# Folding butterfly stages into block-diagonal matrices on TensorE, in a two-layer transformer kernel

## The chip, the cores and the metric

The kernel runs on one core of a Trainium2 chip, as one program for its engines: TensorE (PE; weight loads are shown apart as PEld), VectorE (DVE), ScalarE (ACT), GpSimd (POOL) and SyncE (SP), which issues most transfers. Each engine works through its own instructions in order and waits on semaphores for the others. The metric is the device time of one execution in microseconds.

## What is computed

Eight sequences of 1024 tokens and 256 features pass through two layers. Layer 0 is causal attention with 16 heads plus a mixture of eight experts (one per token); layer 1 is an attention with a per-token metric, not causal, plus a feed-forward part whose two weight matrices are each followed or preceded by a butterfly transform of 10 stages on the 1024 hidden features:

```python
def butterfly(y, weights, dim):
    for stage in range(weights.shape[0]):
        s = 2 ** stage
        nb = dim // (2 * s)
        yr = y.reshape(*lead, nb, 2, s)
        a, b = yr[..., 0, :], yr[..., 1, :]
        w = weights[stage].reshape(nb, s, 2, 2)
        na = w[..., 0, 0] * a + w[..., 0, 1] * b
        nb2 = w[..., 1, 0] * a + w[..., 1, 1] * b
        y = jnp.stack([na, nb2], axis=-2).reshape(*lead, dim)
    return y
...
# layer 1: gelu(butterfly(x @ W_exp + b_exp, up) + up_bias),
#          then butterfly(., down) @ W_con + b_con + down_bias
```

Stage s pairs the hidden features i and i + 2^s. A transform is linear and doesn't depend on the tokens, so the kernel applies the up transform to W_exp and b_exp, and the transposed down transform to W_con, once, on the chip. Everything after that uses the finished matrices.

## The kernel before

**Order of the work.** `stages()` (L484) writes eight streams of stages, each with a due time in periods: `second` (scores, exponentials, products with the values), `first` (row maxima of the next head group), `ahead` (query and key inputs of the group after that), `chain` (normalisation, router, output projection), `bulk` and `metric` (feed-forward, experts and metric of layer 1), `tiles` (experts of the first blocks, and combinations) and `butterfly`. A period is one group of four heads of one sequence in one layer: 64 in all, four per block of (layer, sequence), 48 score matmuls in a layer 0 period. The first two blocks (periods 0 to 7) are layer 0, then the layers alternate. `Desk.run` (L444) deals the streams into one list. It keeps a modelled clock for each engine, takes the TensorE stage with the earliest due time whose inputs are ready, and places a stage of another engine when that engine is at most `BACKLOG` behind TensorE, or when `now` is over `LATE` = 0.12 periods past its due time (L463 and L464). `now` is the latest due time of a score or max that was placed (L479). Where no TensorE stage is ready it takes the stage that will be ready soonest (L473), with `due` left as the loop above set it. Each engine's program then walks this list and emits its own part, so the list fixes the order on every engine, SP's transfers included.

**Butterflies.** `butterfly_stages()` (L182) gives 20 steps k, ten for up and ten for down, due from -0.9 to 3.8. A step has two halves and three lanes (`FLY_LANES`, L580): rows 0 to 127 of the matrix on GpSimd, rows 128 to 255 on VectorE, and for the up chain the one-row bias, a lane of its own, on VectorE. A lane of a half is four multiplies into the temporary `hid` and two additions back (L1510 to L1516 and L1644 to L1650), all of 128x256 elements or 1x256. The hidden features lie along the free axis, so the factors are the same for every partition; `fly_load` (L756) spreads one stage's 4 x 512 factors over all partitions, 1 MB, into `metric` or `wcon` by turns, and SP waits for step k (L837 to L847) before it loads step k + 2. Up works in `wexp` and `bias_row`; between the chains `bias_turn` (L1040) turns the bias into a column and `con_load` (L848) brings W_con transposed into `normT`, where down works. `con_turn` (L1045) then turns the result into `wcon` with 16 transposes. `normT`, `hid` and `metric` are used by the layer 1 stages from block 2 on, whose `ln_turn` needs `con_turn`.

**The opening.** VectorE computes the statistics of block 0 (L1223), the variance (L1229), the normalisation (L1241); TensorE turns it (L923), forms query and key inputs (L971) and the router's logits (L942); ScalarE, VectorE (L1432) and GpSimd (L1581, L1583) split those inputs in three bfloat16 parts; SP spreads them into `qstack` and `kstack` (L793, L794); then come the maxima (TensorE L912, VectorE L1191) and the first score (L880). The first lane of VectorE waits for all the later weights (`weights_rest`) before it starts (L1504), and it stands in this list ahead of the variance. GpSimd's `ln_bias` (L1595) waits for the same.

## Time and profile before

| | us |
|---|---|
| median of 3 runs (4497.14 to 4499.3) | 4497.3 |
| the profiled execution | 4504.37 |
| its span, first to last instruction | 4502.6 |
| TensorE matmul busy, share of the span | 4063.8, 90% |
| VectorE busy | 3112.3, 69% |
| ScalarE busy | 2327.8, 52% |
| GpSimd busy | 961.6, 21% |

The durations below come from the profiled execution alone. An engine is busy while an instruction of it runs; waiting, branching and issuing of transfers don't count. PEclk is the granted TensorE clock as a share of full speed. A row such as `L1191 DVE ... x124 | 81.6, 681 | 21.3 <-PE max L915` gives line, engine, operation, count, busy us in total, mean ns of one, and the idle time ahead of them with what ended it.

### The profile page before, as it was taken

The numbers are of one execution on the slowest core, as the hardware profiler recorded it, in microseconds if no ns is written. First come the engines' busy times: TensorE is split into PE (matmuls) and PEld (weight loads), VectorE is DVE, ScalarE is ACT, GpSimd is POOL, SyncE is SP. The second block draws the span as 40 slices with busy tenths as digits, with TensorE's granted clock in tenths as the row PEclk, the third lists the DMA queues.
The fourth block names the chain that finished last, engine by engine and source line by source line (L and its number), as shares of the span: only waits on it lengthen the run. The fifth ranks groups of instructions, "written<-read, shape, count | busy, mean of one in ns | idle before, by whom it ended". The sixth has DMA issues, their size and how long they took to land.

```text
span 4502.6 us, 60574 instructions
## 1 busy us (share of the span) xinstructions
PE 4063.8 (90%) x21688; PEld 1886.1 (42%) x21688; DVE 3112.3 (69%) x6463; ACT 2327.8 (52%) x4381; POOL 961.6 (21%) x1075
## 2 busy tenths in 40 slices
PE   3666889999899989999999999999899999999997
PEld 2223345434444345443454344443354434444442
DVE  5998747766577765776676765777657765776773
ACT  0213445555455654556445654556545564465665
POOL 5457311111211122110221112110221112211100
PEclk9758899999999999999999999999999999999999
DMA  5434424234221333223222342213432232221210
GB/s 157 88 88 117 81 62 70 39 74 95 43 29 36 76 83 51 40 44 71 68 39 47 61 86 52 29 42 70 83 51 39 45 71 68 39 48 15 32 22 10
DMA packets 161646, 265.88 MB, mean 59 GB/s; under 512 B 32194, under 2 KB 83650, under 8 KB 157635
## 3 DMA queue, kind: packets, MB, share of 16 engines
q1 hardware_dynamic: 155202, 245.22, 28.5%
q0 software_dynamic: 6144, 16.79, 1.5%
q8 instruction: 173, 2.83, 0.3%
q14 instruction: 127, 1.03, 0.1%
HBM read 114.85 MB, written 44.83 MB: 35 GB/s over the span
## 4 chain that ended last, share of the span: by engine, by line
PE 66%; DVE 13%; DMA 7%; issue 5%; ACT 3%; SPq 3%; POOL 3%; POOLq 0%; DVEq 0%; ACTq 0%
PE pv L899 15%; PE score L880 13%; PE max L912 12%; DVE maxes L1191 4%; PE fill L1036 4%; PE fill L971 4%; PE fill L1026 4%; DVE hid L1512 3%; PE fill L1016 2%; PE fill L1000 2%; PE fill L1008 2%; DMA moved<-sorted_y,place 2%; PE fill L960 2%; ACT prob L1073 2%; PE fill L933 2%
## 5 line engine op out<-in xcount | busy, mean ns | idle before, releaser
L1073 ACT ACTIVATE prob<-score 128x512 f32<-128x512 f32 (+3 forms) x3584 | 1842.9, 552 | 1517.5 <-PE score L880 1499.8
L1191 DVE TENSOR_REDUCE maxes<-max 128x1 f32<-128x512 f32 (+3 forms) x3584 | 2050.3, 626 | 600.9 <-PE max L912 403.8
L912 PE MATMUL max<-kstack,qstack 96*128 96x512 bf16 (+3 forms) x3584 | 1157.9, 369 | 169.9 <-DVE maxes L1191 155.2
L880 PE MATMUL score<-qstack,kstack 99*128 99x512 bf16 (+3 forms) x3584 | 1203.7, 367 | 54.4 <-ACT prob L1073 41.5
L899 PE MATMUL pv<-prob,values 128*17 128x512 f32 (+3 forms) x7168 | 893.4, 571 | 34.6 <-POOL prob L1567 32.9
L880 PEld LDWEIGHTS score<-qstack,kstack 99*128 99x128 bf16 x3584 | 331.6, 99 | 864.2 <-ACT prob L1073 597.8
L912 PEld LDWEIGHTS max<-kstack,qstack 96*128 96x128 bf16 x3584 | 347.9, 99 | 705.6 <-DVE maxes L1191 443.8
L1567 POOL TENSOR_SCALAR_AFFINE_SELECT prob<-prob 128x512 f32<-128x512 f32 x256 | 166.6, 651 | 998.4 <-ACT prob L1073 998.3
L1581 POOL TENSOR_SCALAR part<-rest 128x512 bf16<-128x512 f32 x128 | 79.8, 624 | 880.1 <-DVE rest L1432 874.5
L899 PEld LDWEIGHTS pv<-prob,values 128*17 128x17 f32 x7168 | 120.3, 96 | 336.1 <-issue 251.4
L1036 PE MATMUL fill<-wcon,hid 128*128 128x256 f32 x1024 | 260.9, 384 | 0.0
L1026 PE MATMUL fill<-normT,wexp 128*128 128x256 f32 x1024 | 258.5, 385 | 0.4 <-DVE rest L1420 0.3
L1577 POOL TENSOR_TENSOR rest<-rest,part 128x512 f32<-128x512 f32 x64 | 74.0, 1156 | 756.1 <-DVE part L1439 756.1
L915 PE MATMUL max<-causal,ident_bf 128*128 128x128 bf16 x1024 | 232.6, 231 | 0.0
L1036 PEld LDWEIGHTS fill<-wcon,hid 128*128 128x128 f32 x1024 | 193.7, 192 | 48.8 <-issue 9.5
L1026 PEld LDWEIGHTS fill<-normT,wexp 128*128 128x128 f32 x1024 | 192.2, 192 | 44.5 <-issue 4.9
L960 PE MATMUL fill<-w_tile,xT_tile 128*128 128x256 f32 x480 | 143.7, 427 | 14.8 <-DVE tok L1449 13.4
L1583 POOL TENSOR_TENSOR part<-rest,part 128x512 bf16<-128x512 f32 x128 | 148.6, 1161 | 10.7
L971 PE MATMUL fill<-srcT,w0qk 128*128 128x512 f32 x256 | 144.7, 656 | 6.3 <-DVE tok L1449 4.5
L1008 PE MATMUL fill<-normT,wm 128*128 128x512 f32 x256 | 128.6, 629 | 5.8 <-DVE y_tile L1401 4.1
L971 PE MATMUL fill<-srcT,w1qk 128*128 128x512 f32 x256 | 128.9, 597 | 0.2 <-DVE hid L1491 0.2
L915 PEld LDWEIGHTS max<-causal,ident_bf 128*128 128x128 bf16 x1024 | 104.4, 102 | 53.6 <-issue 9.0
(174 smaller groups left out, 3581.4 us busy)
## 6 DMA issues: line engine op xcount, KB each, us to landing
qstack<-part SPq DMA_DIRECT2D x384, 128.0 KB, 6.5
kstack<-part SPq DMA_DIRECT2D x384, 128.0 KB, 7.0
w_tile<-in_expert_w SPq DMA_DIRECT2D x120, 384.0 KB, 3.1
x_tile<-sorted_x SPq DMA_DIRECT2D x120, 128.0 KB, 3.1
sorted_y<-y_tile SPq DMA_DIRECT2D x120, 128.0 KB, 1.7
acc<-in_x SPq DMA_DIRECT2D x8, 1024.0 KB, 5.5
x_scratch<-acc SPq DMA_DIRECT2D x32, 256.0 KB, 2.1
acc<-x_scratch SPq DMA_DIRECT2D x8, 1024.0 KB, 4.8
```

The source lines that it names most:

```text
L880: pe.matmul(c.score[n_score % N_SCORE][:, c0:HALF], c.kstack[slot][0:SROWS + MROWS, j, kt * P:(kt + 1) * P], c.qstack[slot][0:SROWS + MROW ...
L899: m = pe.matmul(c.pv[32 * j:32 * j + VC, c0:HALF], c.values[bi % 2][:, kt, QH * quad + j, :], c.prob[o.rank["score", (n, hq, kt, 3)] // QH ...
L912: m = pe.matmul(bank[:, 0:width], c.qstack[slot][0:SROWS, j, t * P:(t + 1) * P], c.kstack[slot][0:SROWS, j, half * HALF:half * HALF + widt ...
L915: m = pe.matmul(bank[:, width - P:width], c.ident_bf[:], c.causal[:], start=False, stop=True)
L960: m = pe.matmul(bank[:, 0:D], c.xT_tile[:, k, :], c.w_tile[:, k, :], start=(k == 0), stop=(k == KC - 1))
L971: m = pe.matmul(bank[:], c.wqk[L][:, i, quad, :], c.srcT[bi % 2][:, i, half * HALF:(half + 1) * HALF], start=(i == 0), stop=last)
L1008: m = pe.matmul(bank[:], c.wm1[:, i, mt * P:(mt + 1) * P], c.normT[:, i, half * HALF:(half + 1) * HALF], start=(i == 0), stop=last)
L1026: m = pe.matmul(bank[:, i * QUARTER:(i + 1) * QUARTER], c.wexp[:, k, (2 * hp + i) * P:(2 * hp + i + 1) * P], c.normT[:, k, q * QUARTER:(q ...
L1036: m = pe.matmul(bank[:, half * D:(half + 1) * D], c.ffn_hidden()[:, ht, half * P:(half + 1) * P], c.wcon[:, ht, :], start=(ht == 0), stop= ...
L1073: act.activation(c.prob[step_ % 2][:, j, c0:HALF], c.score[n_score % N_SCORE][:, c0:HALF], ACT.Exp, scale=SCALE).then_inc(s["act_exp"], 1)
L1191: dve.tensor_reduce(c.maxes[n % 2][:, half, j, t:t + 1], c.max[n_max % N_MAX][:, 0:width], AX, ALU.max, negate=True).then_inc(s["dve_max"], 1)
L1567: pool.affine_select(out=view, in_=view, compare_op=ALU.is_ge, fill=0.0, base=0, pattern=[[0, QH], [1, P]], channel_multiplier=-1).then_in ...
```

## The change

The hidden features are split as 8 tiles of 128. A stage below 2^7 pairs features inside a tile: the seven low stages of a chain together are a block-diagonal matrix of eight blocks of 128x128. These are built from eight identities in `normT` (up in `normT[:, 0]` on VectorE, down in `normT[:, 1]` on GpSimd), side by side, with the former lanes of four multiplies and two additions, and TensorE multiplies the blocks into the weights (`fold`). The three high stages pair whole tiles; the weights lie with the hidden feature on the partition, so a factor is one number per partition: ScalarE multiplies with it as `scale`, VectorE multiplies and adds (`high`). The down chain takes its high stages first, on `wcon`, and then the fold; the up chain folds first, on a transposed W_exp that is loaded into `metric` (`up_load`), then takes the high stages, and `up_turn` transposes the result into `wexp`. The bias goes through the same matrix as a column per tile (`fold_bias`) and small operations for its high stages (`high_bias`). Loads are one half of a stage, 512 KB, into one buffer for each chain; each half is loaded again when its half of the stage before is done. W_con, the high factors and biases are loaded ahead of the other weights under `weights_fly`; `weights_rest` has the others.

The chains are two streams, up due from 0.0 to 4.5 and down from 0.0 to 4.0. `Desk.run` starts `now` at -2.0, holds `fly`, `high` and `bcon` stages back while they are due more than `EARLY` = 0.15 periods after `now`, and sets `due` in the branch that takes the soonest stage. The diff, cut:

```diff
-def butterfly_stages():
-    out = []
-    for k in range(2 * STAGES):
-        if k == STAGES:
-            out += [("bias_turn", ()), ("con_load", ())]
-        out += [("fly", (k, half, tile)) for half in range(2) for tile in range(3 if k < STAGES else 2)]
-    return out + [("con_turn", (hp,)) for hp in range(4)] + [("bm1", ())]
...
+LOW, HIGH = 7, STAGES - 7
+UP, DOWN = 0, 1
+
+
+def up_stages():
+    out = [("bcon", ())] + [("high", (DOWN, st, g)) for st in range(HIGH) for g in range(2)]
+    out += [("fly", (UP, k, half)) for k in range(LOW) for half in range(2)]
+    out += [("fold_bias", ()), ("high_bias", ()), ("up_load", ())] + [("fold", (UP, b2)) for b2 in range(4)]
+    out += [("high", (UP, st, g)) for st in range(HIGH) for g in range(2)]
+    return out + [("up_turn", (hp,)) for hp in range(4)] + [("bm1", ())]
+
+
+def down_stages():
+    return [("fly", (DOWN, k, half)) for k in range(LOW) for half in range(2)] + [("fold", (DOWN, b2)) for b2 in range(4)]
...
-    if kind == "fly" and args[0] >= STAGES:
-        return [("con_load", ())]
-    if kind == "con_turn":
-        return [("fly", (2 * STAGES - 1, 1, 0)), ("fly", (2 * STAGES - 1, 1, 1))]
+    if kind in ("fold_bias", "up_load"):
+        return [("fly", (UP, LOW - 1, 1))]
+    if kind == "fold":
+        return [("up_load", ())] if a == UP else [("fly", (DOWN, LOW - 1, 1)), ("high", (DOWN, HIGH - 1, 1))]
+    if kind == "high":
+        if args[1:] == (0, 0):
+            return [("fold", (UP, 3)), ("high_bias", ())] if a == UP else []
+        return [("high", (a, args[1], 0) if args[2] else (a, args[1] - 1, 1))]
+    if kind == "up_turn":
+        return [("high", (UP, HIGH - 1, 1)), ("fold", (DOWN, 3))]
...
+        now = -2.0
...
+                    if kind in ("fly", "high", "bcon") and due > now + self.EARLY:
+                        later = min(later, (due, k)) if later else (due, k)
+                        continue
                     if t <= self.clock["pe"] + 0.1 and (self.clock[engine] <= self.clock["pe"] + self.BACKLOG
                                                         or now > due + self.LATE):
                         best = (-99.0, k, t)
...
+            elif soon is None:
+                due, k = later
+                self.put(k, self.begin(k))
+                continue
             else:
                 t, k = soon
+                due = self.streams[k][self.at[k]][0]
                 self.clock["pe"] = max(self.clock["pe"], t)
...
-    butterfly = spread(butterfly_stages(), -0.9, 3.8)
-    return Desk((second, first, ahead, chain, bulk, metric, tiles, butterfly)).run()
...
+    up, down = spread(up_stages(), 0.0, UP_END), spread(down_stages(), 0.0, DOWN_END)
+    return Desk((second, first, ahead, chain, bulk, metric, tiles, up, down)).run()
+
+
+M_END, Q_END, UP_END, DOWN_END = 0.88, 0.35, 4.5, 4.0
...
-    def fly_load(k):
-        which, stage = ("up", k) if k < STAGES else ("down", 2 * STAGES - 1 - k)
-        sp.dma_start(c.fly_w[k % 2], a[which][stage].rearrange("(o c) j -> o c j", o=1).to_broadcast(
-            (P, 4, FH // 2))).then_inc(s[f"fly_in{k % 2}"], 16)
+    def fly_load(chain, k, half):
+
+        src = a["up"][k] if chain == UP else a["down"][LOW - 1 - k]
+        sp.dma_start(c.fly_w[chain][:, half], src[:, half * QUARTER:(half + 1) * QUARTER].rearrange(
+            "(o c) j -> o c j", o=1).to_broadcast((P, 4, QUARTER))).then_inc(s[f"fly_{('up', 'down')[chain]}{half}"], 16)
...
-    sp.dma_start(c.bcon[:], bcast(a["b_con"], D)).then_inc(s["weights_rest"], 16)
-    fly_load(0)
-    fly_load(1)
+    sp.dma_start(c.dbias, bcast(a["down_bias"], D)).then_inc(s["weights_fly"], 16)
+    sp.dma_start(c.bcon[:], bcast(a["b_con"], D)).then_inc(s["weights_fly"], 16)
+    for dst, src in ((c.wcon, a["wcon"]), (c.high_w, a["high"]), (c.bexp, a["b_exp"])):
+        sp.dma_start(dst[:], src).then_inc(s["weights_fly"], 16)
+    for half in range(2):
+        fly_load(UP, 0, half)
+        fly_load(DOWN, 0, half)
...
+        elif kind == "fly" and args[1] < LOW - 1:
+            chain, k, half = args
+            made = f"{FLY_LANES[chain]}_fly"
+            sp.wait_ge(s[made], o.after(made, "fly", chain, k, half))
+            fly_load(chain, k + 1, half)
+        elif kind == "up_load":
+            sp.wait_ge(s["dve_fly"], o.after("dve_fly", "fly", UP, LOW - 1, 1))
+            sp.dma_start(c.up, a["wexpT"]).then_inc(s["up_in"], 16)
...
+        elif kind == "fold_bias":
+            pe.wait_ge(s["weights_fly"], 16 * FLY_WEIGHTS)
+            pe.wait_ge(s["dve_fly"], o.after("dve_fly", "fly", UP, LOW - 1, 1))
             for ht in range(HT):
-                m = pe.transpose(bank[:, ht:ht + 1], c.bias_row[0:1, ht * P:(ht + 1) * P], c.ident[0:1, 0:1])
+                m = pe.matmul(bank[:, ht:ht + 1], c.fly_rows[UP][:, ht * P:(ht + 1) * P], c.bexp[:, ht:ht + 1],
+                              start=True, stop=True)
             m.then_inc(s["pe_fill"], 1)
-        elif kind == "con_turn":
+        elif kind == "fold":
+            chain, b2 = args
+            if b2 == 0 and chain == UP:
+                pe.wait_ge(s["dve_fly"], o.after("dve_fly", "fly", UP, LOW - 1, 1))
+                pe.wait_ge(s["up_in"], 16)
+            elif b2 == 0:
+                pe.wait_ge(s["pool_fly"], o.after("pool_fly", "fly", DOWN, LOW - 1, 1))
+                pe.wait_ge(s["dve_high"], o.after("dve_high", "high", DOWN, HIGH - 1, 1))
+            rows = (c.up, c.wcon)[chain]
+            for k in range(2):
+                ht = 2 * b2 + k
+                m = pe.matmul(bank[:, k * D:(k + 1) * D], c.fly_rows[chain][:, ht * P:(ht + 1) * P], rows[:, ht, :],
+                              start=True, stop=True)
+            m.then_inc(s["pe_fill"], 1)
+        elif kind == "up_turn":
...
+                pe.wait_ge(s["dve_high"], o.after("dve_high", "high", UP, HIGH - 1, 1))
...
+                m = pe.transpose(bank[:, k * P:(k + 1) * P], c.up[:, 2 * hp + k // 2, (k % 2) * P:(k % 2 + 1) * P], c.ident[:])
             m.then_inc(s["pe_fill"], 1)
...
+        elif kind == "high":
+            chain, st, g = args
+            if chain == UP:
+                act.wait_ge(s["act_fill"], o.after("act_fill", "fold", UP, 3))
+            else:
+                act.wait_ge(s["weights_fly"], 16 * FLY_WEIGHTS)
+                act.wait_ge(s["dve_bcon"], 1)
+            if o.before("dve_high", 1, "high", *args):
+                act.wait_ge(s["dve_high"], o.before("dve_high", 1, "high", *args))
+            for k, (x, y, f) in enumerate(high_pairs(c, chain, st, g)):
+                t = c.fly_t[0].rearrange("p (k d) -> p k d", k=4)
+                act.activation(t[:, 2 * k, :], y, ACT.Identity, scale=f[1])
+                m = act.activation(t[:, 2 * k + 1, :], x, ACT.Identity, scale=f[2])
+            m.then_inc(s["act_high"], 1)
...
+def butterfly(c, chain, k, half):
+
+    z = 2 ** (k if chain == UP else LOW - 1 - k)
+    y = c.fly_rows[chain].rearrange("p (n a s) -> p n a s", a=2, s=z)
+    n = y.shape[1]
+    ns = slice(half * n // 2, (half + 1) * n // 2)
+    t = c.fly_t[chain].rearrange("p (i n s) -> p i n s", i=4, s=z)
+    wt = c.fly_w[chain][:, half].rearrange("p i (n s) -> p i n s", s=z)
+    return y[:, ns, 0], y[:, ns, 1], t, wt
+
+
+
...
+FLY_MATRIX = ((0, 1, 2, 3), (0, 2, 1, 3))
+
+
+def high_pairs(c, chain, st, g):
+
+    rows = (c.up, c.wcon)[chain]
+    m = st if chain == UP else HIGH - 1 - st
+    out = []
+    for k in (2 * g, 2 * g + 1):
+        x = k // 2 ** m * 2 ** (m + 1) + k % 2 ** m
+        out.append((rows[:, x, :], rows[:, x + 2 ** m, :], [c.high_w[:, chain, m, r, k:k + 1] for r in FLY_MATRIX[chain]]))
+    return out
...
+        elif kind == "bcon":
+            dve.wait_ge(s["weights_fly"], 16 * FLY_WEIGHTS)
+            dve.tensor_tensor(c.bcon[:], c.bcon[:], c.dbias, ALU.add).then_inc(s["dve_bcon"], 1)
+        elif kind == "fly" and args[0] == UP:
+            _, k, half = args
+            if (k, half) == (0, 0):
+                dve.wait_ge(s["dve_bcon"], 1)
+                dve.tensor_copy(c.fly_rows[UP].rearrange("p (h n) -> p h n", h=HT), c.ident[:].rearrange(
+                    "p (o n) -> p o n", o=1).to_broadcast((P, HT, P))).then_inc(s["dve_start"], 1)
+                dve.wait_ge(s["dve_start"], 1)
+                if o.so_far("dve_high", at):
+                    dve.wait_ge(s["dve_high"], o.so_far("dve_high", at))
+            dve.wait_ge(s[f"fly_up{half}"], 16 * (k + 1))
+            va, vb, t, wt = butterfly(c, UP, k, half)
             if fly_n:
                 dve.wait_ge(s["dve_fly"], fly_n)
             for r, src in enumerate((va, vb, va, vb)):
-                m = dve.tensor_tensor(t[0:p, r], src, wt[0:p, fly_matrix(k)[r]], ALU.mult)
+                m = dve.tensor_tensor(t[:, r], src, wt[:, FLY_MATRIX[UP][r]], ALU.mult)
             m.then_inc(s["dve_fly"], 1)
...
+        elif kind == "high":
+            chain, st, g = args
+            dve.wait_ge(s["act_high"], o.after("act_high", "high", *args))
+            for k, (x, y, f) in enumerate(high_pairs(c, chain, st, g)):
+                t = c.fly_t[0].rearrange("p (k d) -> p k d", k=4)
+                dve.scalar_tensor_tensor(out=x, in0=x, scalar=f[0], in1=t[:, 2 * k, :], op0=ALU.mult, op1=ALU.add)
+                m = dve.scalar_tensor_tensor(out=y, in0=y, scalar=f[3], in1=t[:, 2 * k + 1, :], op0=ALU.mult, op1=ALU.add)
+            m.then_inc(s["dve_high"], 1)
...
+        elif kind == "high_bias":
+            had = o.before("dve_high", 2 * HIGH + 1, "high_bias")
+            dve.wait_ge(s["dve_fill"], o.after("dve_fill", "fold_bias"))
+            dve.wait_ge(s["dve_fly"], fly_n)
+            for m in range(HIGH):
+                y = c.bexp[:].rearrange("p (n a s) -> p n a s", a=2, s=2 ** m)
...
+                for r in range(4):
+                    x = dve.tensor_tensor(t[:, r], y[:, :, r % 2], wt[:, r], ALU.mult)
+                x.then_inc(s["dve_high"], 1)
+                dve.wait_ge(s["dve_high"], had + 2 * m + 1)
+                dve.tensor_tensor(y[:, :, 0], t[:, 0], t[:, 1], ALU.add)
+                dve.tensor_tensor(y[:, :, 1], t[:, 2], t[:, 3], ALU.add).then_inc(s["dve_high"], 1)
+            dve.wait_ge(s["dve_high"], had + 2 * HIGH)
+            dve.wait_ge(s["weights_rest"], 16 * REST_WEIGHTS)
+            dve.tensor_tensor(c.bexp[:], c.bexp[:], c.upb[:], ALU.add).then_inc(s["dve_high"], 1)
...
+        elif kind == "fly" and args[0] == DOWN:
+            _, k, half = args
+            if (k, half) == (0, 0):
+                eye = c.fly_rows[DOWN].rearrange("p (h n) -> p h n", h=HT)
+                pool.memset(eye, 0.0).then_inc(s["pool_start"], 1)
+                pool.wait_ge(s["pool_start"], 1)
+                pool.affine_select(out=eye, in_=eye, compare_op=ALU.not_equal, fill=1.0, base=0, pattern=[[0, HT], [-1, P]],
+                                   channel_multiplier=1).then_inc(s["pool_start"], 1)
+                pool.wait_ge(s["pool_start"], 2)
+            pool.wait_ge(s[f"fly_down{half}"], 16 * (k + 1))
+            va, vb, t, wt = butterfly(c, DOWN, k, half)
```

## Rows read from the trace of the kernel before

**Rows 1.** The page: busy time by engine; TensorE's busy tenths in 40 slices.

```profile
PE 4063.8 (90%) x21688; PEld 1886.1 (42%) x21688; DVE 3112.3 (69%) x6463; ACT 2327.8 (52%) x4381; POOL 961.6 (21%) x1075
PE   3666889999899989999999999999899999999997
```

**Rows 2.** Chain of waits, 140 to 150 us: start, us, what.

```profile
145.87 1.03 PE score L880 x2
```

**Rows 3.** Stretches: length, busy PE, PEld, DVE, ACT, POOL (instructions), PEclk, DMA share, GB/s.

```profile
0.00:145.86 145.86, 62.19 (x203) 34.47 (x203) 96.74 (x216) 8.65 (x14) 72.98 (x106) 0.95 0.52 140
145.86:232.70 86.84, 55.58 (x249) 20.30 (x249) 83.95 (x160) 23.68 (x52) 45.42 (x55) 0.66 0.35 84
232.70:373.05 140.35, 89.51 (x388) 42.52 (x387) 120.67 (x239) 27.78 (x61) 79.30 (x92) 0.65 0.33 89
373.05:444.00 70.95, 49.64 (x262) 20.64 (x260) 63.04 (x112) 25.57 (x58) 53.69 (x69) 0.82 0.47 121
444.00:505.20 61.20, 50.95 (x271) 20.37 (x269) 52.46 (x98) 27.29 (x60) 34.82 (x43) 0.78 0.43 94
505.20:562.00 56.80, 47.84 (x302) 24.39 (x302) 33.80 (x73) 26.45 (x59) 15.47 (x19) 0.94 0.43 87
1577.90:1628.40 50.50, 47.07 (x290) 23.42 (x291) 34.22 (x82) 26.79 (x59) 10.10 (x14) 0.97 0.40 82
```

**Rows 4.** The same stretches, instructions on tile hid alone.

```profile
0.00:145.86 145.86, 0.00 (x0) 0.00 (x0) 45.59 (x71) 0.00 (x0) 34.45 (x42) 0.95 0.52 140
145.86:232.70 86.84, 0.00 (x0) 0.00 (x0) 51.73 (x86) 0.00 (x0) 35.36 (x42) 0.66 0.35 84
232.70:373.05 140.35, 0.00 (x0) 0.00 (x0) 71.95 (x114) 0.00 (x0) 56.51 (x70) 0.65 0.33 89
373.05:444.00 70.95, 0.00 (x0) 0.00 (x0) 38.31 (x54) 0.00 (x0) 44.85 (x57) 0.82 0.47 121
444.00:505.20 61.20, 0.00 (x0) 0.00 (x0) 26.82 (x36) 0.00 (x0) 24.71 (x30) 0.78 0.43 94
```

**Rows 5.** Groups by line and shape, VectorE to 505 us.

```profile
L1512 DVE TENSOR_TENSOR hid<-normT,metric 1x256 f32<-1x256 f32 x40 | 26.6, 718 | 0.1
```

**Rows 6.** Timeline of the opening: start, us, engine, instruction, idle before it.

```profile
15.67 2.37 DVE L1223 BATCH_NORM_STATS2 stats<-acc 128x6 f32<-128x256 f32 x7
35.84 0.43 DVE L1505 TENSOR_TENSOR bcon<-bcon,normT 128x256 f32<-128x256 f32 x1 [17.81 <-DMA bm<-in_bm]
36.19 3.59 DVE L1512 TENSOR_TENSOR hid<-wexp,metric 128x256 f32<-128x256 f32 x4
41.43 0.63 DVE L1229 BATCH_NORM_AGGREGATE mv<-stats 128x2 f32<-128x6 f32 x8
47.00 1.43 DVE L1512 TENSOR_TENSOR hid<-wexp,metric 128x256 f32<-128x256 f32 x4
54.58 4.63 POOL L1595 TENSOR_TENSOR acc<-acc,b0o 128x2048 f32<-128x2048 f32 x1 [1.52 <-DVE tok L1241]
68.22 0.74 DVE L1432 SCALAR_TENSOR_TENSOR rest<-fill,b0qk,part 128x512 f32<-128x512 f32 x1
69.01 3.78 PE L971 MATMUL fill<-srcT,w0qk 128*128 128x512 f32 x4 [0.97 <-DVE rest L1432]
78.53 0.74 DVE L1432 SCALAR_TENSOR_TENSOR rest<-fill,b0qk,part 128x512 f32<-128x512 f32 x1
85.49 0.71 SPq L793 DMA_DIRECT2D qstack<-part  x1
```

**Rows 7.** Groups by line, whole span: VectorE's L1409, ScalarE's L1113.

```profile
L1409 DVE SCALAR_TENSOR_TENSOR acc<-moved,gates,acc 128x256 f32<-128x256 f32 x64 | 36.8, 615 | 64.5 <-DMA moved<-sorted_y,place 64.5
L1113 ACT COPY xT_tile<-fill 128x256 f32<-128x256 f32 x120 | 44.9, 374 | 71.3 <-PE fill L954 71.1
```

**Rows 8.** The page's groups: TensorE's float32 matmuls of the expansion.

```profile
L1026 PE MATMUL fill<-normT,wexp 128*128 128x256 f32 x1024 | 258.5, 385 | 0.4 <-DVE rest L1420 0.3
```

**Rows 9.** Transfers of the first 500 us: issue, KB each, us to landing.

```profile
metric<-in_up SPq DMA_DIRECT2D x5, 1024.0 KB, 5.0
```

170 lines of the change are left out of this document (62 added, 108 removed).

## The prediction

> **What bounds the kernel now.** I read the page first, for where the engines are full, then the busy time by period, then the butterflies alone, then the order of the start. On the page TensorE is busy for 90% of the span, but not evenly: its slices stand at 3 and 6 over the first four of 40 and at 8 or 9 almost everywhere from the fifth on [rows 1]. So nearly all that can be won without touching TensorE's own work lies in the first 510 us.
>
> The program is a row of 64 head groups, which I call periods. Period 0 opens at 145.87, with the first score matmul that the chain of waits shows [rows 2], and I cut the others at their first score. In periods 0 to 3 VectorE is busy 83.95 of 86.84 us, 120.67 of 140.35, 63.04 of 70.95 and 52.46 of 61.20, while TensorE idles for 31, 51, 21 and 10 us [rows 3]. VectorE sets the pace there. In period 4, which holds no butterfly, the picture turns: VectorE 33.80 of 56.80. A late period of the same layer, at 1577.90, takes 50.50 with TensorE at 47.07. The granted clock goes along: 0.65 to 0.82 in periods 0 to 3, a mix of its two levels (1.2 GHz is 0.5, 2.4 GHz is 1.0) where TensorE keeps stopping, 0.97 in the late one.
>
> The operations on the tile `hid`, which up to here are the butterflies alone, take 234.4 us and 361 instructions of VectorE, 195.9 us and 241 of GpSimd: 45.6, 51.7, 72.0, 38.3 and 26.8 us of VectorE in the opening and the four periods [rows 4]. What VectorE does there for the rest of the kernel is the difference: 51.1, 32.2, 48.7, 24.7 and 25.6 us. A notable part of the butterflies is the bias: one row of one partition costs VectorE 26.6 us in one half of its multiplies, 718 ns for one of them [rows 5], as much as 128 rows do.
>
> **The change part by part.** *Butterflies removed.* 360 VectorE and 240 GpSimd instructions go, 234.4 and 195.9 us.
>
> *Low stages added.* 7 stages x 2 halves x 6 instructions of 128x256 = 84 on VectorE (up) and 84 on GpSimd (down). At the mean of the rows, 234.4 / 361 = 0.65 us, VectorE pays 55 us; GpSimd at 195.9 / 241 = 0.81 pays 68. Ends: four of these took 1.43 us (0.36 each) at 47.00 and 3.59 us (0.90 each) at 36.19, when GpSimd multiplied at the same time [rows 6]; so 30 to 76 us. I take 0.65, because GpSimd's own share falls to a third, yet runs in the same periods.
>
> The pair of prices has a rule behind it. The Trainium skill, "SBUF — State Buffer", section "Who interferes with whom", says that a VectorE instruction with two SBUF inputs contends with a GpSimd instruction that reads SBUF, one blocking the other for its whole length. It speaks against this change, since low stages and high stages on VectorE have two such inputs while GpSimd runs the other chain. The trace agrees in the 0.36 beside the 0.90. By the rule at its worst, with every one of the 84 at 0.90, the sum below would lose 21 us; GpSimd runs butterflies for 68 of some 300 us, so I don't take that.
>
> *High stages added.* 3 stages x 2 groups x 2 chains = 12 steps, each four ScalarE multiplies and then four VectorE `scalar_tensor_tensor`. The nearest VectorE row is the expert combination of the same form and size, 615 ns; the nearest ScalarE row a copy of 128x256, 374 ns [rows 7]. That is 48 x 0.615 = 30 us of VectorE and 48 x 0.374 = 18 us of ScalarE, which is busy below half of these periods and hides its part. But VectorE waits in order for ScalarE's four: 4 x 0.374 = 1.5 us a step, with the maxima of the row reductions (and so TensorE's max banks) queued behind it. Ends 0, where ScalarE runs ahead, and 12 x 1.5 = 18; I take 9, half way, as no row is nearer to one end.
>
> *Bias and small work.* The identity copy of 128x1024 is four times a 128x256 operation at 0.36 us, 1.5 us. The 19 tiny bias operations take 1.5 us at the rate of L1229, eight small ones in 0.63 us [rows 6]; with a wait between each pair I take 3. VectorE in all: 55 + 30 + 9 + 5 = 99 in place of 234 us.
>
> *TensorE.* 16 fold matmuls of float32 128x256 are 32 instructions; the same form runs 1024 times in 258.5 us of busy time [rows 8], so 8 us, and 12 if each took its 385 ns alone; the 8 columns for the bias I put at 2 us; 16 transposes stay, on the other matrix. I take 10 us, on the path, since TensorE is close to full by then.
>
> *Loads.* 20 loads of 1 MB become 28 of half a megabyte, 5.0 us to land today [rows 9]. Each is issued by SP after a wait for the half before it, so the `stack`, tile and store transfers queue behind these waits. The wait is for work laid out in the same order, and a half's next turn comes two turns later; by the due times (below) that is over 20 us. I cost it at 0, with 24 x 1 us as the other end if order and time drift apart.
>
> *Due times.* Before, the butterflies are due from -0.9, so they run in the opening; after, from 0.0 to 4.5, and a new rule holds them back until 0.15 of a period ahead. Dealing the chain by its planned costs, I place 6 high steps and 2 low halves in period 0, about 5 low halves in each of 1 and 2, 2 halves, the folds and 3 high steps in 3, 3 high steps in 4.
>
> **The opening.** VectorE idles 17.81 us for the last small weight load in front of its first butterfly, and the variance of block 0 (L1229) waits behind that until 41.43 [rows 6]. The statistics end at 18.04. After, the variance can follow there: 41.4 - 18.0 = 23.4 us, and every link behind it moves along. The next delay: the second half of the score inputs leaves TensorE at 72.8 (69.01 + 3.78), but VectorE is in butterflies and takes it only at 78.53, and the stack's first transfer goes out at 85.49 [rows 6]. Without these I estimate 0.7 us each for the turns of ScalarE and VectorE (L1432 takes 0.74) and 2 for GpSimd's two operations, so a stack that goes out at 76.3, 9 us sooner. Then 2 us of butterflies before the normalisation at 50.1. Sum 34 us; ends 23 (the first alone) and 40. GpSimd's addition to `acc`, which still waits for the weights, could come in between: weights at 35.8 plus 4.6 is 40.4, while GpSimd takes the first half of the score inputs after 68.2 + 0.7 today, so after 43.5 with 25.4 us less; it is clear of that.
>
> **Periods 0 to 4.** VectorE's rest of the kernel plus its share of the new work:
> period 0: 32.2 + 1.5 + 6 x 2.46 + 4.5 + 2 x 3.9 = 61, I take 65;
> period 1: 48.7 + 5 x 3.9 = 68, I take 72;
> period 2: 24.7 + 5 x 3.9 = 44, I take 50;
> period 3: 25.6 + 8 + 3 x 2.46 + 3 + 2.5 = 46, I take 55 with the folds.
> The 4 to 6 us on top are what periods 0 to 3 leave between VectorE's busy time and their length today (3, 20, 8 and 9 us). TensorE's floor lies below: busy time times granted clock is 37, 58, 41 and 40 us [rows 3]. Period 4, which does four expert tiles with no butterfly, takes 56.8, so 50 to 65 is what such a period is worth. Sum 242 in place of 359.3: 117 us. Period 4 gets its 3 high steps beside 23 us of VectorE's idle time, and 3 us for the rest: +3.
> Total: 34 + 117 - 3 = 148 us off the profiled run of 4504.4, which is 4356; the median of the runs is 7 us below the profiled one, so 4350.
>
> **The planner.** One edit reaches every later period: where the planner finds TensorE idle it now sets `due` to the item's own (in the branch at L473), before it kept that of the last stream looked at. From period 9 on this last stream is the tiles', with its next item some periods ahead, so `now` ran ahead and the test for lateness (L464) passed always: vector and scalar work was placed as soon as it was ready. After, it also has to find its engine free, or be 0.12 of a period late. No row shows that order in the later periods. What can be won or lost is TensorE's idle time, 3.4 us in the period at 1577.90 and 9 in period 4 [rows 3], which was planned with a true `now`. I take 0, with 30 us either way.
>
> **The rivals.**
> Forecast, chance 0.70: VectorE's early load falls by more than half and periods 0 to 3 shrink to 242 us. 4350, own range 4300 to 4400.
> Less, 0.13: the handover between ScalarE and VectorE costs its full 18 us, every low instruction 0.90, the waits on SP 24, and the up chain is late for the first normalisation that needs it. For it: VectorE is in order and the chain of 12 handovers is serial. Against: 23 us of idle VectorE in period 4, and half a period of slack. 4350 + 9 + 21 + 24 + 16 = 4420.
> More, 0.10: periods 0 to 3 reach TensorE's floor (176 us) as the clock comes back to the 0.97 of the late period, and the opening wins 40. 4350 - 66 - 6 = 4278.
> Slower, 0.05: the planner's new order starves TensorE in all of the 56 periods from 8 on, because normalisation and router chains run late. It decides from 148 / 56 = 2.6 us a period; at 4 us it gives 4350 + 224 = 4574. Against: TensorE idles 3.4 us in the period at 1577.90, so the loss would have to double it.
> No effect, 0.02: the early stretch is bound by transfers of the tiles and not by VectorE. Against: TensorE waits there for the maxima. 4490.
>
> **How the numbers follow.** The predicted time is the forecast's, 4350. The range leaves out the slower and the no-effect case and the far ends of the others: 4275 to 4425. Faster by over 0.2% (9 us, about what a measurement of this kernel can tell from no change) has 0.93, the first three cases; within 0.2% 0.02; slower 0.05.
>
> **What would show it.** Right: the first score comes near 111 us, the variance at 18; VectorE's work on `hid` and `normT` near 90 us; periods 0 to 3 end near 355 with TensorE's slices there at 7 to 9 and the clock above 0.9; later periods keep their 50 to 87 us. Wrong: VectorE idles before the high steps for ScalarE by over 2 us each; SP or VectorE waits for the `up` loads; the gain of the first 510 us comes back as TensorE idle time behind period 8.

## The result, and the profile after

The changed kernel takes 4394.5 us (median of 4, 4391.8 to 4397.9) beside 4498.3 for the kernel before: ratio 0.9767, interval 0.9754 to 0.9779. It is faster, as forecast, and slower than the 4350 us of the forecast by 44. The profiled execution took 4397.9 us, its span is 4396.2.

The page of the changed kernel, busy time by engine and TensorE's busy tenths with its clock, answers to [rows 1]:

```profile
PE 4036.5 (92%) x21728; PEld 1894.8 (43%) x21728; DVE 2955.8 (67%) x6255; ACT 2351.4 (53%) x4437; POOL 830.8 (19%) x921
PE   5788999989999899998899989999889998999997
PEclk8799999999999999999999999999999999999999
```

VectorE lost 156 us and GpSimd 131, and TensorE's early slices, 3 6 6 6 before, stand at 5 7 8 8.

The stretches of the changed kernel, opening and periods 0 to 4, with the columns of [rows 3]:

```profile
0.00:107.30 107.30, 61.31 (x219) 35.27 (x219) 57.68 (x158) 9.52 (x16) 43.06 (x70) 0.86 0.67 177
107.30:178.50 71.20, 54.44 (x280) 26.13 (x280) 57.58 (x117) 34.18 (x79) 33.74 (x39) 0.74 0.43 93
178.50:255.70 77.20, 58.39 (x314) 27.78 (x315) 56.54 (x138) 25.37 (x56) 36.41 (x47) 0.86 0.53 135
255.70:315.10 59.40, 47.70 (x290) 20.49 (x291) 49.18 (x119) 25.97 (x57) 26.14 (x37) 0.94 0.55 133
315.10:368.50 53.40, 48.25 (x301) 24.10 (x300) 38.11 (x86) 38.69 (x89) 12.38 (x17) 0.94 0.38 67
368.50:411.10 42.60, 39.46 (x267) 16.25 (x267) 31.83 (x72) 25.53 (x56) 12.52 (x16) 1.00 0.43 69
```

The opening went from 145.9 to 107.3 us, periods 0 to 3 from 359.3 to 261.2. Period 4 looks like a further gain, 42.6 in place of 56.8, but TensorE runs 267 matmuls in it where 302 ran before [rows 3]: work was moved out, and period 6 takes 103.3 where 81.8 stood. From the start of period 4 to that of period 8 the two kernels agree, 266.3 and 265.8 us. So the account is read at period 8:

| start of, us | before | after | gain so far | forecast |
|---|---|---|---|---|
| period 0 | 145.9 | 107.3 | 38.6 | 34 |
| period 4 | 505.2 | 368.5 | 136.7 | 151 |
| period 8 | 771.5 | 634.3 | 137.2 | 148 |
| end of span | 4502.6 | 4396.2 | 106.4 | 148 |

The early part gave 137 of its 148 us. From period 8 to the end the kernel before takes 3731.1 us and the changed one 3761.9: 30.8 us are given back where nothing of the butterflies is left. Of one cycle of eight late periods, 28 to 35, first the kernel before and then the changed one (length, busy PE, PEld, DVE, ACT, POOL, clock, DMA share, GB/s):

```profile
2103.30:2628.70 525.40, 497.03 (x2708) 232.39 (x2709) 360.58 (x763) 290.50 (x548) 93.55 (x99) 0.97 0.31 56
```

```profile
1962.00:2494.60 532.60, 497.03 (x2709) 233.72 (x2708) 361.05 (x763) 290.69 (x548) 94.09 (x99) 0.96 0.30 55
```

The same work on every engine, and 7 us more between the pieces. It is no odd one out: the cycles of eight from period 12 to 59 lose 2.8 to 13.5 us each, while periods 8 to 11 gain 10.4. TensorE's waits in that cycle, before and then after (line waited for: us in total, times, longest):

```profile
PE max L912 <- DVE maxes L1191: 15.2, 21, 4.3
PE score L880 <- ACT prob L1073: 4.0, 7, 1.2
```

```profile
PE max L933 <- DVE maxes L1250: 23.7, 30, 8.0
PE score L901 <- ACT prob L1106: 1.7, 4, 0.6
```

TensorE waits 8.5 us longer for VectorE's maxima, in longer single waits. VectorE is not busier; the maxima stand behind other work in its order.

What the butterflies cost now, groups by line and shape on VectorE and ScalarE to 480 us, with the idle time before them:

```profile
L1575 DVE TENSOR_TENSOR hid<-normT,metric 128x256 f32<-128x256 f32 x56 | 29.2, 580 | 0.1
L1578 DVE TENSOR_TENSOR normT<-hid 128x256 f32<-128x256 f32 x14 | 7.9, 567 | 0.5
L1579 DVE TENSOR_TENSOR normT<-hid 128x256 f32<-128x256 f32 x14 | 7.2, 516 | 0.0
L1586 DVE SCALAR_TENSOR_TENSOR wcon<-wcon,high_w,hid 128x256 f32<-128x256 f32 x12 | 9.2, 764 | 6.2 <-ACT hid L1191 6.2
L1587 DVE SCALAR_TENSOR_TENSOR wcon<-wcon,high_w,hid 128x256 f32<-128x256 f32 x12 | 8.4, 698 | 0.0
L1587 DVE SCALAR_TENSOR_TENSOR metric<-metric,high_w,hid 128x256 f32<-128x256 f32 x12 | 6.5, 540 | 0.0
L1586 DVE SCALAR_TENSOR_TENSOR metric<-metric,high_w,hid 128x256 f32<-128x256 f32 x12 | 5.8, 480 | 3.8 <-ACT hid L1191 3.8
L1190 ACT ACTIVATE hid<-metric,high_w 128x256 f32<-128x256 f32 x12 | 6.1, 506 | 0.8 <-DVE metric L1587 0.8
```

Low stages 44.3 us (forecast 55), VectorE's part of the high stages 29.9 (30), its waits for ScalarE 10.0 (9). ScalarE's four groups are alike, 24.1 us in all where 18 was put down.

### The profile page after: what moved, and what is told of

It reads as the page before. It is cut to its first block, busy times and chain, and to the rows that moved or that the text cites. A ratio compares the mean times of both kernels' runs of the same rounds, so it can differ in the third digit from the quotient of the medians.

```text
span 4396.2 us, 60337 instructions
## 1 busy us (share of the span) xinstructions
PE 4036.5 (92%) x21728; PEld 1894.8 (43%) x21728; DVE 2955.8 (67%) x6255; ACT 2351.4 (53%) x4437; POOL 830.8 (19%) x921
## 4 chain that ended last, share of the span: by engine, by line
PE 70%; DVE 10%; DMA 7%; issue 5%; POOL 3%; SPq 3%; ACT 2%; POOLq 0%; DVEq 0%; ACTq 0%
PE pv L920 15%; PE score L901 14%; PE max L933 12%; PE fill L1055 5%; DVE maxes L1250 5%; PE fill L992 4%; PE fill L1045 4%; PE fill L1021 2%; PE fill L1029 2%; PE fill L981 2%; PE fill L1037 2%; ACT prob L1106 2%; DMA moved<-sorted_y,place 2%; DMA x_tile<-sorted_x 1%; PE fill L1000 1%
## 5 line engine op out<-in xcount | busy, mean ns | idle before, releaser
L933 PE MATMUL max<-kstack,qstack 96*128 96x512 bf16 (+3 forms) x3584 | 1140.2, 365 | 194.1 <-DVE maxes L1250 178.7
L920 PE MATMUL pv<-prob,values 128*17 128x512 f32 (+3 forms) x7168 | 882.4, 565 | 33.4 <-POOL prob L1658 31.2
L1055 PE MATMUL fill<-wcon,hid 128*128 128x256 f32 x1024 | 272.0, 398 | 0.0
L1055 PEld LDWEIGHTS fill<-wcon,hid 128*128 128x128 f32 x1024 | 201.8, 199 | 50.2 <-issue 10.2
L1674 POOL TENSOR_TENSOR part<-rest,part 128x512 bf16<-128x512 f32 x128 | 148.6, 1161 | 10.7
```

Of the source, the lines that this page charges most:

```text
L920: m = pe.matmul(c.pv[32 * j:32 * j + VC, c0:HALF], c.values[bi % 2][:, kt, QH * quad + j, :], c.prob[o.rank["score", (n, hq, kt, 3)] // QH ...
L933: m = pe.matmul(bank[:, 0:width], c.qstack[slot][0:SROWS, j, t * P:(t + 1) * P], c.kstack[slot][0:SROWS, j, half * HALF:half * HALF + widt ...
L1055: m = pe.matmul(bank[:, half * D:(half + 1) * D], c.ffn_hidden()[:, ht, half * P:(half + 1) * P], c.wcon[:, ht, :], start=(ht == 0), stop= ...
```

## The experiments

In each, "period 8 to the end" is the span's end less the first score of period 8, as in the table above. All ratios are to the kernel before, measured beside. The diffs are cut to the lines that matter.

### The planner's line alone, both ways

The changed kernel without the line:

```diff
                 t, k = soon
-                due = self.streams[k][self.at[k]][0]
```

> The changed kernel with one line of it undone: where the planner takes the soonest stage, due is again left as the loop set it. Theory A: this line alone costs the later periods their time. Periods 12, 20, 28, 36, 44 and 52 go back from 58 to 60 us to the 49 to 51 of before, the first 630 us stay as in the changed kernel within 10 us, and the time is 4394 - 41 = 4353, 4340 to 4368. Theory B: the later loss comes from the changed start (other loads, other phase), not from that line: 4394, within 8.

Measured: 4365.9 us, ratio 0.9704 (0.9688 to 0.972). Period 8 to the end takes 3730.1 us: Theory A held, the loss is gone with that line. The start differs too: the first score comes at 182.1 us, yet period 4 starts at 368.2, as in the changed kernel with its 368.5.

The kernel before with that line added, and nothing else of the change:

```diff
                 t, k = soon
+                due = self.streams[k][self.at[k]][0]
```

> The kernel before with that one line alone added. Theory A: the later periods lose what the changed kernel lost between its periods 12 and 56, some 40 us, so 4538, 4520 to 4555, with periods 12, 20 and 28 near 59 us. Theory B: no loss, 4498 within 8.

Measured: 4520.0 us, ratio 1.0043 (1.0026 to 1.006). The loss shows without any new butterfly, though smaller than the 40 us expected: period 8 to the end takes 3754.2 us, 23 more than before, and the start is 6 us shorter.

### The lateness test always true, throughout and from period 8

> The changed kernel with the planner's test of lateness always true: vector, scalar and transfer stages are placed as soon as their inputs are ready, in all periods, and due stays the item's own. Theory A (holding these stages back while their engine is behind costs TensorE waits for the maxima): the stretch from period 8 to the end takes 3725 to 3735 us, as where the old line kept the test true by accident, in place of 3762. With the first 630 us as in the changed kernel that is 4363, 4350 to 4380. Theory B: it is the old line's mixture that helped and not the early placing: from period 8 on 3755 or more, 4385 to 4410.

```diff
-                                                        or now > due + self.LATE):
+                                                        or True):
```

Measured: 4391.3 us, ratio 0.9769 (0.9753 to 0.9785). The total missed, the split did not: period 8 to the end takes 3728.6 us, as Theory A has it, while the first score slips to 141.2 and period 8 starts 18 us later than in the changed kernel. So the same test helps the opening and costs later. The next run keeps both good halves:

```diff
-                                                        or now > due + self.LATE):
+                                                        or now > due + self.LATE or now >= 8.0):
```

> The changed kernel, whose planner goes by the new due line until its clock stands at 8 periods, and from there on takes the lateness test as always true (as the stale due had it in the kernel before, from about period 9). Nothing is left out. Theory A (the opening's gain and the later loss are separate things: the gain of 150 us up to period 5 is that of the work removed, the later loss is the order the planner writes with the new due): the first score and period 8 stand where the changed kernel has them (near 105 and 634 us), from period 8 to the end it takes 3728 to 3732 us as in the two runs with an old order instead of 3762, so 4358 to 4368 us. Rival B (the later loss is a debt of the opening, work that was put off and must be made up): period 8 to the end stays near 3760 us and the time near 4394.

Measured: 4364.6 us, ratio 0.9696 (0.9682 to 0.9709), inside Theory A's range. First score 107.4, period 8 at 630.2, from there 3736.0 us. Rival B falls: nothing is owed from the opening. TensorE's waits over periods 28 to 35 of this run:

```profile
PE max L933 <- DVE maxes L1250: 16.4, 21, 4.8
PE score L901 <- ACT prob L1106: 4.7, 8, 1.2
```

Both lines are back near those of the kernel before, and the cycle takes 524.0 us. It has the lowest median of all kernels here, 1.4 us below the one without the line, which is within what a run scatters.

Over all kernels the split is clean. Period 8 to the end: 3754 to 3766 us for every one that goes by the true due time there, 3726 to 3736 for every one with the stale due or with a test that always passes. The lists that the planner writes say the same. Worked out with `stages()` of each kernel, from the first score of period 8 on the list is one and the same, item for item, for the kernel before, the changed kernel without the line and the retimed kernel below, whatever butterflies they hold. The kernel before with the line added has, from period 5 on, the list of the changed kernel but for some items of periods 13 and 29. So the later loss is the order in that list, and nothing of the new stages themselves.

### Retiming without the new stages

The kernel before, its own butterflies due from 0.0 to 4.5 and held back as in the change:

```diff
-    butterfly = spread(butterfly_stages(), -0.9, 3.8)
+    butterfly = spread(butterfly_stages(), 0.0, 4.5)
```

> The kernel before with its own butterflies due from 0.0 to 4.5 and held back until 0.15 of a period ahead, and nothing else. Theory C: the opening gains by the due times alone: the first score comes at 107 to 112 in place of 146. The 46 us of VectorE's butterflies that stood there go into periods 0 to 3, so the total is 4498 - 38 + 46 = 4506, 4485 to 4525. Theory D: the opening gains because the new loads come first or because the work is less: first score at 140 to 146, total near 4498.

Measured: 4510.7 us, ratio 1.0025 (1.0015 to 1.0034), in Theory C's range. Its opening and the rest up to period 4:

```profile
0.00:105.90 105.90, 61.62 (x213) 34.52 (x214) 59.38 (x167) 8.65 (x14) 42.99 (x70) 0.84 0.65 173
105.90:502.30 396.40, 243.56 (x1143) 96.41 (x1140) 347.84 (x645) 101.66 (x221) 234.79 (x285) 0.70 0.34 88
```

The opening is as short as in the changed kernel, 105.9 us, and period 4 starts at 502.3, only 2.9 us earlier than before. VectorE is busy for 347.84 of the 396.40 us between. The 40 us of the opening were lent: while VectorE paces, moving its work behind the first score gains nothing. The forecast's 34 us for the opening hold only together with the work that was removed.

### The new stages early

The changed kernel, both chains due from -0.9 (their ends 0.7 and 0.2 of a period earlier), nothing held back:

```diff
-                    if kind in ("fly", "high", "bcon") and due > now + self.EARLY:
+                    if False:
```

> The changed kernel with its two streams due from -0.9 (up to 3.8, down to 3.8) and nothing held back. Theory C: the first score comes later than 107, by the part of the new work that VectorE does ahead of it, 115 to 135, and periods 0 to 3 are shorter by about as much or less: 4394 to 4415. Theory D: the opening stays near 107, since the first weights of the butterflies now land early, and the idle time of VectorE there (49.6 us) takes the work for nothing: 4370 to 4385.

Measured: 4431.3 us, ratio 0.9845 (0.9829 to 0.9862): both ranges missed, on the slow side. The first score comes at 163.8 us, later than Theory C's 115 to 135. Two waits up to period 4, which starts at 390.9, one of TensorE and one of VectorE:

```profile
PE fill L944 <- DVE tok L1300: 51.0, 3, 44.0
DVE hid L1575 <- DMA metric<-in_up: 13.6, 1, 13.6
```

TensorE waits 51.0 us for the normalised tokens of block 0, since VectorE's high steps now stand ahead of and between the normalisation; in the changed kernel that wait is 21.7. And run early, the butterflies do wait for their loads. In the changed kernel, where the stages are held back, neither VectorE nor GpSimd waits for such a load, so there the loads cost nothing, as forecast.

The start of period 8, the mark of the table above, sets this run beside the last one:

| start of period 8, us | old times | new times, held back |
|---|---|---|
| old stages | 771.5 | 782.2 |
| new stages | 669.6 | 634.3 |

The new stages, with the planner's line in them, are worth 102 us by themselves. The new times alone lose 11, but gain 35 once the work is gone.

### What the early periods wait for

Four kernels with the changed kernel's list, instruction for instruction the same order except as said. First VectorE's low stages, each instruction cut to one element, `tensor_tensor(t[:, r, 0:1, 0:1], ...)`:

> The changed kernel with the 84 low-stage operations of the up chain on VectorE cut to one element for each partition, in the same order with the same waits; the up transform is left out by that. They took 44.3 us in periods 0 to 2, and will take about 6. Theory V (VectorE's work sets the pace of the early periods, one for one): 4394 - 38 = 4356, 4345 to 4368. Theory F (with 10 to 20 us of VectorE idle in each of these periods, something else sets it): 4380 to 4394.

Measured: 4387.5 us, ratio 0.9761 (0.9745 to 0.9777). Theory V fell, although the edit took less than it assumed: cut to one element the 84 operations still take 18 us in place of the 6 expected. One for one the 25 us less of VectorE would have given 4369. The stretches of periods 0 to 3:

```profile
107.10:176.10 69.00, 54.29 (x281) 26.00 (x281) 53.20 (x123) 34.19 (x79) 32.92 (x39) 0.72 0.45 100
176.10:250.00 73.90, 58.62 (x314) 27.09 (x315) 44.89 (x131) 25.37 (x56) 35.38 (x47) 0.84 0.54 137
250.00:310.50 60.50, 50.56 (x290) 21.80 (x291) 40.27 (x119) 25.97 (x57) 24.78 (x37) 0.86 0.55 130
310.50:362.70 52.20, 47.58 (x300) 23.72 (x299) 38.10 (x86) 38.69 (x89) 12.33 (x17) 0.93 0.39 68
```

VectorE's busy time falls from 201.4 to 176.5 us over the four, their length from 261.2 to 255.6. A further 25 us off VectorE are worth 6: after the change its busy time no longer paces the early part.

The same cut on GpSimd:

> The changed kernel with the 84 low-stage operations of the down chain on GpSimd cut to one element for each partition, same order, same waits; the down transform's low stages are left out by that. Theory P (GpSimd blocks VectorE's operations with two inputs): VectorE's low multiplies fall from 580 ns to 420 and its first high operations from 730 to 480, 12 to 18 us of VectorE in periods 0 to 2, and the time by as much where VectorE sets the pace: 4376 to 4384. Theory Q: GpSimd's part is off the path and the prices stay: 4388 to 4398.

Measured: 4379.2 us, ratio 0.9738 (0.9722 to 0.9754), 15 us below the changed kernel and inside the range 4376 to 4384. Periods 0 to 2:

```profile
103.70:169.50 65.80, 50.65 (x280) 24.14 (x280) 53.51 (x117) 34.14 (x79) 20.72 (x39) 0.79 0.46 101
169.50:245.60 76.10, 59.86 (x314) 27.70 (x314) 53.75 (x138) 25.35 (x55) 22.64 (x51) 0.83 0.56 137
245.60:300.60 55.00, 47.22 (x290) 20.33 (x291) 45.89 (x120) 25.66 (x57) 13.55 (x33) 0.94 0.60 143
```

Periods 0 to 3 are 12.3 us shorter (5.4, 1.1, 4.4 and 1.4). VectorE, none of whose work was cut, is busy 10.2 us less in periods 0 to 2: one of its low multiplies takes 507 ns in place of 580. How much of the 12.3 came through VectorE and how much through GpSimd's own order the run does not separate: TensorE's waits for VectorE's maxima fall from 20.7 to 17.4 us in these periods, those for GpSimd's masks from 12.8 to 11.2. At the rate of the run before, 25 us of VectorE for 6, the 10.2 would be worth only 2 or 3, an estimate. So the time inside the range is no proof of Theory P, whose multiplies were to fall to 420 ns.

ScalarE's 48 multiplies of the high stages cut to one element, `act.activation(t[:, 2 * k, 0:1], y[:, 0:1], ...)`:

> The changed kernel with ScalarE's 48 multiplies of the high stages cut to one element for each partition, so that VectorE finds them done sooner; the high stages are wrong by that, with one clear of the temporary added on VectorE (about 1 us). VectorE's wait ahead of the high steps is 10.0 us in 12 places. Theory V: these waits are on the path, 4385 to 4390. Theory F: nothing, 4391 to 4398.

Measured: 4374.2 us, ratio 0.9731 (0.9715 to 0.9747), 20 us below the changed kernel and more than either theory expected. The two periods that hold the high steps, 0 and 3:

```profile
104.20:168.60 64.40, 45.53 (x280) 20.54 (x280) 59.56 (x117) 29.04 (x79) 33.73 (x39) 0.87 0.44 97
304.40:353.90 49.50, 47.07 (x300) 23.18 (x299) 38.05 (x86) 34.20 (x89) 12.46 (x17) 0.97 0.41 73
```

They are 6.8 and 3.9 us shorter, 10.7 together; TensorE's clock in period 0 stands at 0.87 in place of 0.74. VectorE's waits for ScalarE ahead of the high steps fall from 10.0 us to 2.0 with the edit, so the 10.7 can be that handover alone; what ScalarE's own time costs beside it the run does not separate. Another 3 us lie in the opening, ahead of any high step, and the rest behind period 4; over all these runs, with the opening's list unchanged, the first score moves between 103.7 and 108.1, so that part is not put down to the edit.

The same multiplies moved to VectorE, with nothing left out:

```diff
-                act.activation(t[:, 2 * k, :], y, ACT.Identity, scale=f[1])
-                m = act.activation(t[:, 2 * k + 1, :], x, ACT.Identity, scale=f[2])
+                dve.tensor_scalar(t[:, 2 * k, :], y, f[1], None, ALU.mult)
+                m = dve.tensor_scalar(t[:, 2 * k + 1, :], x, f[2], None, ALU.mult)
```

> The changed kernel with the same list in the same order, but the 48 multiplies of the high stages (128x256, 0.374 us each on ScalarE, 18 us) made by VectorE as one-input multiplies ahead of its own; ScalarE has no part in the high stages and the handover falls away. Nothing is left out. Theory S (ScalarE's 18 us stand in front of exponentials that TensorE waits for, and VectorE has room, as the run with its low stages cut showed: 38 us less of it gave 6 us): VectorE gains some 48 times 0.28 us, 13 us (an estimate from the 128x256 adds), and loses the 10 us that it waits for ScalarE, so the time falls by 8 to 18 us, to 4376 to 4386. Rival V (VectorE is what the early periods wait for): no better than the changed kernel, 4392 to 4405 us.

Measured: 4401.6 us, ratio 0.9772 (0.9759 to 0.9786), not to be told from the changed kernel. Theory S is not borne out: no gain came, and Rival V's range holds the time. The first group of multiplies, from the groups by line of the early periods, and the stretch of period 0:

```profile
L1579 DVE TENSOR_SCALAR hid<-wcon,high_w 128x256 f32<-128x256 f32 x12 | 9.5, 795 | 0.1
```

```profile
108.10:181.10 73.00, 50.80 (x281) 23.74 (x281) 69.72 (x142) 24.98 (x55) 33.57 (x39) 0.79 0.42 91
```

The four groups of twelve take 26.0 us, twice the 13 expected. The two periods with high steps are longer, period 0 by 1.8 us and period 3 by 3.1, and VectorE is busy for 69.7 of the 73.0 us of period 0. That does not contradict the run with the low stages cut: there period 0 lost only 4.4 us of VectorE. That a VectorE this full holds period 0 is argued from its busy time, not shown by a run.

Both edits together:

> The changed kernel with both edits: the planner's lateness test always true from period 8 on, and the high stages' multiplies on VectorE. Nothing is left out. If the two losses are independent their gains add: 4394 less about 30 less 8 to 18, so 4343 to 4358 us. If the gain of one is swallowed by the other (the early periods' gain comes back as a wait in the later ones), near the better one alone, 4362 to 4370 us.

Measured: 4375.3 us, ratio 0.9722 (0.9709 to 0.9736), above both ranges and 11 us above the planner's edit alone. As the multiplies brought nothing by themselves, there was no gain to add. Why it is slower by 11 us stays open: the profiled executions of the two take 4369.5 and 4368.2 us, and from period 8 to the end 3732.8 and 3736.0.

## Why the forecast was right in sign and 44 us short

Of the 44 us, 31 are the planner's line and 11 the early periods. The rest is that the median lies 3 us under the profiled execution, where the forecast took 7.

*What bounds the kernel before* was right. VectorE paced the early periods: with the same work merely retimed it stays busy for 347.84 of 396.40 us and period 4 hardly moves.

*Low stages*, 0.65 us each: they took 0.53 (44.3 / 84). The choice against 0.90 for every one was right in size. The rule behind the 0.90, that a two-input instruction of VectorE contends with a GpSimd instruction that reads SBUF, is from the Trainium skill, "SBUF — State Buffer", section "Who interferes with whom". The traces agree: a low multiply takes 580 ns beside GpSimd's butterflies and 507 without them, and the last section shows it instruction by instruction.

*High stages.* VectorE's 30 us and the handover's 9 came out at 29.9 and 10.0. ScalarE's multiplies took 24.1 us, not 18, since a copy is not priced like a multiply by a factor per partition (374 ns against 502). Whether ScalarE "hides its part", as forecast, stays open: the run that cut them gave 10.7 us in the two periods where they stand, hardly more than the handover. The Trainium skill, "ScalarE: Activation LUTs", section "What ACT_TABLE_LOAD costs", has an activation at 186 ns plus 0.833 ns an element and 93 more for a per-partition operand, an estimate of 492 ns here; the rows' 498 to 506 agree.

*TensorE's* 10 us came out at 10.7: 8.8 for the folds and 1.9 for the bias columns.

*The opening.* It gained 38.6 us against 34; the first link is plain in the timeline of VectorE there:

```profile
15.69 2.37 DVE L1282 BATCH_NORM_STATS2 stats<-acc 128x6 f32<-128x256 f32 x7
18.09 0.64 DVE L1288 BATCH_NORM_AGGREGATE mv<-stats 128x2 f32<-128x6 f32 x8
```

The variance follows the statistics at 18.09 (forecast 18), and the first score comes at 107.3 (forecast 111).

*Periods 0 to 3.* The step that failed is the length of a period as VectorE's work plus 4 to 6 us (9 in period 3, with the folds), although the rows before leave 3, 20, 8 and 9. VectorE's work was put at 219 us, 7 of them waits for ScalarE; it was busy for 201.4, as the low stages came in 11 under. The margins were 23 us in all and measured 60, so the periods took 261.2 us, 19 more than the 242. Once VectorE's load had fallen, its busy time no longer set the length: it idles for 60 of the 261 us, and still TensorE waits most for its maxima, which come late in VectorE's order, and next for GpSimd's masks. TensorE's largest waits in these periods, two before and four after:

```profile
PE max L912 <- DVE maxes L1191: 34.8, 23, 4.7
PE pv L899 <- POOL prob L1567: 19.4, 11, 9.8
```

```profile
PE max L933 <- DVE maxes L1250: 20.7, 20, 6.9
PE pv L920 <- POOL prob L1658: 12.8, 8, 9.9
PE fill L1000 <- DVE rest L1491: 5.9, 3, 4.0
PE score L901 <- ACT prob L1106: 5.1, 10, 1.0
```

The 9.9 us is one wait, up to 214.75, for a mask that GpSimd makes after its scatters:

```profile
198.76 1.06 POOL L1698 DMA_INDIRECT sorted_x<-tok,place  x1 [3.46 <-DVE tile_ex L1455]
213.08 0.96 POOL L1698 DMA_INDIRECT sorted_x<-tok,place  x1 [0.30 <-issue]
```

The kernel before has such a wait too (9.8 us). And the clock, forecast above 0.9, stands at 0.74 and 0.86 in periods 0 and 1. With 4.6 us more than forecast from the opening and 3.5 more from periods 4 to 7, that leaves the early part at 137 instead of 148 us. What each wait is worth was tested only by the cuts above: 6 us for VectorE's low stages, 12.3 for GpSimd's, 10.7 for ScalarE's multiplies.

*The planner*, taken at 0 with 30 either way, is the term that was mis-sized: 30.8 us from period 8 on, just past the end of its range. It was named as a part that reaches every later period, and the mark given for it, TensorE's idle time behind period 8, is what the trace shows. The argument for 0 looked at how much idle time there was to win, not at what a later placement of VectorE's work does to the maxima behind it. It also has the stale due letting the test pass always; by the planner's own code it does so in most blocks of layer 1, and not in those of layer 0. The Slower rival is right that the order makes TensorE wait, at 30.8 / 56 = 0.55 us a period on average, where 2.6 would have decided. Its reason, late normalisation and router chains, is not what shows in the cycle above: there the waits that grew most are those for the maxima. The two measured parts, 4504.4 - 137.2 + 30.8, give the profiled 4398, as they must, being read from the same two traces. What stays open is which pieces of VectorE's work do the blocking, period by period.

## What to carry to other kernels

When an engine that paces a stretch is relieved, forecast the stretch from the wait that ends last then, not from the old pacer's new busy time plus a margin. Work that is only moved out of the way is given back while the same engine still paces. One line of a planner that touches every later period deserves a run of its own, with nothing else of the change in it.

## What the hardware showed unexpectedly

One VectorE instruction can be held until a large GpSimd addition ends. In the changed kernel, VectorE's timeline and then GpSimd's:

```profile
115.47 2.80 DVE L1586 SCALAR_TENSOR_TENSOR wcon<-wcon,high_w,hid 128x256 f32<-128x256 f32 x1 [1.73 <-ACT hid L1191]
118.20 0.85 DVE L1587 SCALAR_TENSOR_TENSOR wcon<-wcon,high_w,hid 128x256 f32<-128x256 f32 x1
```

```profile
113.47 4.53 POOL L1686 TENSOR_TENSOR acc<-acc,b0o 128x2048 f32<-128x2048 f32 x1
```

An instruction of that line took 480 ns on the other matrix; this one took 2.80 us, 2.3 more, and ended 0.27 us after the addition. TensorE then waited 4.89 us for the maxima behind it. With the multiplies moved to VectorE it is a one-input instruction that is held in the same place, again to the end of the addition:

```profile
114.80 4.13 DVE L1579 TENSOR_SCALAR hid<-wcon,high_w 128x256 f32<-128x256 f32 x1
```

```profile
114.26 4.52 POOL L1684 TENSOR_TENSOR acc<-acc,b0o 128x2048 f32<-128x2048 f32 x1
```

So fewer inputs did not free it, which may be part of why moving them gained nothing. It is no single case. The changed kernel has 16 such additions of some 4.5 us. The reductions of the maxima that ran beside them kept their usual time, 0.68 us for 128x512. Eight of the additions met a one-input clip of 128x256, whose median is 0.28 us, and held one each for 2.2 to 4.3 us, for instance:

```profile
997.34 4.53 POOL L1686 TENSOR_TENSOR acc<-acc,bcon 128x2048 f32<-128x2048 f32 x1 [5.93 <-DVE tok L1300]
```

```profile
997.18 1.48 DVE L1250 TENSOR_REDUCE maxes<-max 128x1 f32<-128x256 f32 x3
998.58 3.45 DVE L1307 TENSOR_SCALAR tok<-tok 128x256 f32<-128x256 f32 x1
```
